# Split-precision first products in the two sparse experts layers of a four-layer decoder

**Profiler page.** How to read it: one execution, slowest core, us unless ns; L and a number is a source line. 1 busy time by engine, 2 the same in 40 slices (tenths; PEclk the granted TensorE clock), 3 DMA queues, 4 the chain that set the end, 5 groups by cost and what they waited for, 6 DMA issues and landing times. The chain is left out here.

```text
span 2250.9 us, 33679 instructions
## 1 busy us (share of the span) xinstructions
PE 1826.4 (81%) x10588; PEld 1127.8 (50%) x10612; DVE 1509.6 (67%) x4116; ACT 1009.9 (45%) x2371; POOL 614.5 (27%) x953
## 2 busy tenths in 40 slices
PE   6699599489988976777776996574999789999898
PEld 3354366255554544333233554352433367877788
DVE  5667644767745757699988564526889665666655
ACT  3255144246644533455542443243577644444343
POOL 0242165121104310288863320344011010000110
PEclk8689699779966987799995997696799999999899
DMA  9321111331104200000005221133211100000000
GB/s 356 96 67 45 41 42 36 88 114 48 53 19 118 59 8 1 0 1 1 0 2 154 45 52 31 38 111 106 93 38 48 53 5 1 2 1 1 1 1 20
DMA packets 79518, 112.21 MB, mean 50 GB/s; under 512 B 14689, under 2 KB 49953, under 8 KB 78193
## 3 DMA queue, kind: packets, MB, share of 16 engines
q1 hardware_dynamic: 44000, 63.28, 8.5%
q0 software_dynamic: 34720, 46.23, 8.2%
q10 hardware_dynamic: 624, 0.54, 0.1%
HBM read 76.05 MB, written 38.49 MB: 51 GB/s over the span
## 5 line engine op out<-in xcount | busy, mean ns | idle before, releaser
L1088 DVE TENSOR_REDUCE m<-banks 128x1 f32<-128x512 f32 (+3 forms) x512 | 272.4, 583 | 74.2 <-PE banks L1252 47.8
L1528 DVE TENSOR_REDUCE m<-banks 128x2 f32<-128x308 f32 x384 | 166.5, 475 | 129.7 <-PE banks L1852 74.4
L1250 PE MATMUL banks<-K,Qf 32*128 32x512 f32 (+2 forms) x512 | 179.3, 498 | 13.6 <-PEq L372 8.5
L3825 PE MATMUL banks<-hc,w_start 128*128 128x512 f32 x256 | 126.7, 618 | 45.6 <-POOL hc L3761 45.6
L1296 PE MATMUL banks<-Q,K 32*128 32x512 f32 (+2 forms) x512 | 148.9, 483 | 15.2 <-ACT p L1220 7.9
L1796 ACT ACTIVATE p<-banks 128x512 f32<-128x512 f32 x240 | 132.5, 598 | 61.8 <-PE banks L1903 36.9
L3761 POOL TENSOR_TENSOR hc<-sh,cb 128x1024 f32<-128x1024 f32 x64 | 153.0, 2390 | 18.5 <-ACT cb L3784 9.4
L1220 ACT ACTIVATE p<-banks 128x512 f32<-128x512 f32 x256 | 136.9, 602 | 38.7 <-PE banks L1296 38.5
L3728 DVE TENSOR_TENSOR_SCAN sh<-banks,dbx 128x512 f32<-128x512 f32 x128 | 149.5, 1209 | 2.1
L458 PE MATMUL banks<-w_start,xn 128*128 128x128 f32 x192 | 44.2, 384 | 130.2 <-ACT xn L897 41.8
L2206 ACT ACTIVATE p<-banks,negm 128x154 f32<-128x154 f32 x256 | 95.9, 389 | 117.9 <-DVE negm L2099 117.9
(11 more groups left out here) (487 smaller groups left out, 4543.3 us busy)
## 6 DMA issues: line engine op xcount, KB each, us to landing
Qf<-stack_q_plain POOLq DMA_DIRECT2D x48, 256.0 KB, 2.9
Qf<-stack_q_masked POOLq DMA_DIRECT2D x32, 256.0 KB, 3.0
K<-stack_k_self POOLq DMA_DIRECT2D x32, 256.0 KB, 3.1
w_ffn<-ffn_dram SPq DMA_DIRECT2D x1, 6144.0 KB, 37.0
stack_q_plain<-q_hi SPq DMA_DIRECT2D x24, 256.0 KB, 3.0
stack_q_masked<-q_hi SPq DMA_DIRECT2D x16, 256.0 KB, 2.9
stack_k_self<-k_hi SPq DMA_DIRECT2D x16, 256.0 KB, 3.7
K<-stack_k_ctx POOLq DMA_DIRECT2D x48, 80.0 KB, 2.7
```

What stands on the lines that cost most here:

```text
L1088: ins = dve.reduce_max(k.m[:, t, h:h + 1], bank[:, 0:(t + 1) * P if k.kind == "page" else S], AX)
L1250: last = pe.matmul(bank[:, 0:width], k.Qf[rows, n % k.nq, t * P:(t + 1) * P], k.K[rows, n % k.nks, 0:width], start=True, stop=True)
L1528: dve.reduce_max(k.m[:, t:t + 2, h], first_banks[c % 3][:].rearrange("p (a k) -> p a k", a=2)[:, :, 0:S2], AX).then_inc(sem("max_done"), 1)
L3825: last = pe.matmul(y_banks[i][:], w("ident"), k.hc[:, u % 2, i], start=False, stop=(s == NSTATE - 1))
```

**Old kernel.**

| what | value |
|---|---|
| time, median of 3 runs | 2249.47 us (2247.78 to 2263.73) |
| profiled execution: time, span | 2252.69 us, 2250.9 us |
| TensorE / VectorE / ScalarE / GpSimd busy | 81% / 67% / 45% / 27% |
| mean granted TensorE clock | 0.872 of full |
| slots of layer 0 | about 272 to 400 us; TensorE busy 40.00 of 40 us from 280 to 320 |
| slots of layer 2 | about 1436 to 1508 us; TensorE busy 35.25 of 40 us from 1470 to 1510, clock 0.99 |
| heads: router work before the slots | 236 to 271 us and 1382 to 1435 us, clock 0.50 from 1390 to 1430 |
| VectorE copy out of the y bank (L3296) | 0.28 us |
| first product of layer 2 (L3402), one of its two instructions | 593 ns median, 1215 ns longest |
| ScalarE copy 128x512 (L3352) / GpSimd tensor_tensor 128x1024 (L3761) | 585 ns / 2390 ns |

**Task.**

```python
# layer 0 (hidden 512, silu) and layer 2 (hidden 256, relu) each hold an experts layer:
# 2048 tokens of width 128, 8 experts, each token goes to its 2 best
xn = layernorm(x)
scores = xn @ router_w.T                      # layer 2: then a Sinkhorn normalisation
for e in experts:                             # on the tokens that picked e
    h = act(xn @ gate_w[e]) * (xn @ up_w[e])  # the first products: the change is here
    y = h @ down_w[e]
x = x + sum over the two picks of weight * y
```

**Modification.** The first products are split: each weight and each row is held as a rounded high part (`float32r`) and a low part, and a product becomes three `float32r` terms, high x high, high x low and low x high. The high weights go to a new tile `w_hi`, written by ScalarE in pieces of 512 columns in the head of the stage (16 pieces in layer 0, 8 in layer 2; a quarter before the router's ScalarE work, the rest after it). GpSimd subtracts them and leaves the low part in place of the weights. For each slot ScalarE now writes `x_hi` and VectorE the new `x_lo`, after it. A second register holds the offset into `w_hi`. To make room, `lane` shares a tile with `t` and `a`, and `hT` moves into `net.xnT_all`.

```diff
+        self.cut = kind != "bias"
+        if self.cut:
+            self.w_hi = sb("w_hi", [P, E8 * 2 * wide], F32R)
+            self.x_hi, self.x_lo = sb("x_hi", [P, XTS, P], F32R), sb("x_lo", [P, XTS, P], F32R)
-        self.h, self.hT = sb("sh", [P, HS, wide]), sb("shT", [P, HS, wide])
+        self.h = sb("sh", [P, HS, wide])
+        self.hT = net.xnT_all[:, YS * P:YS * P + HS * wide].rearrange("p (n h) -> p n h", n=HS)
...
         def _(pool):
+            for i in range(pieces):
+                high, own = piece_of(i)
+                pool.wait_ge(sem("w_high"), i + 1)
+                pool.tensor_tensor(weights[:, own].bitcast(F32R), weights[:, own], k.w_hi[:, high].bitcast(F32), ALU.subtract).then_inc(sem("w_ready"), 1)
             pool.wait_ge(net.rows_sem, stored)
             pool.wait_ge(sem("index_ready"), 1)
...
+            def low_rows(s):
+                dve.wait_ge(sem("x_high"), s + 1)
+                dve.tensor_tensor(k.x_lo[:, s % XTS, :], xT_bank[:, 0:P], k.x_hi[:, s % XTS, :].bitcast(F32), ALU.subtract).then_inc(sem("xT_taken"), 1)
...
             vector_route(dve, ch, lambda: vector_slots(net, dve, ch, k, ps[6], ps[4], ps[5]))
+            if k.cut:
+                low_rows(0)
+                low_rows(1)
             for s in range(FULL_SLOTS):
                 if not bias:
                     hidden_part(s)
+                if k.cut and s + 2 < FULL_SLOTS:
+                    low_rows(s + 2)
                 if s >= 2:
                     take_result(s - 2)
...
-                nc.scalar.copy(k.xT[:, s % XTS, :], xT_bank[:, 0:P]).then_inc(sem("xT_taken"), 1)
+                if k.cut:
+                    nc.scalar.copy(k.x_hi[:, s % XTS, :], xT_bank[:, 0:P]).then_inc(sem("x_high"), 1)
+                else:
+                    nc.scalar.copy(k.xT[:, s % XTS, :], xT_bank[:, 0:P]).then_inc(sem("xT_taken"), 1)
+
+            def high_weights(lo, hi):
+                for i in range(lo, hi):
+                    high, own = piece_of(i)
+                    nc.scalar.copy(k.w_hi[:, high], weights[:, own]).then_inc(sem("w_high"), 1)
...
+            high_weights(0, beside)
             scalar_route(act)
+            high_weights(beside, pieces)
             take_rows(0)
...
+            def product(out, s, at, cols, width, done):
+                w_hi = k.w_hi[:, bass.ds(at[1] + cols, width)]
+                w_lo = weights[:, bass.ds(at[0] + first + cols, width)].bitcast(F32R)
+                pe.matmul(out, k.x_hi[:, s % XTS, :], w_hi, start=True, stop=False)
+                pe.matmul(out, k.x_hi[:, s % XTS, :], w_lo, start=False, stop=False)
+                pe.matmul(out, k.x_lo[:, s % XTS, :], w_hi, start=False, stop=True).then_inc(sem(done), 1)
...
+                if k.cut:
+                    if s == 0:
+                        pe.wait_ge(sem("w_ready"), pieces)
+                    if relu:
+                        product(gate_banks[s % 2][:], s, at, 0, 2 * hidden, "gate_done")
+                    else:
+                        product(gate_banks[s % 2][:], s, at, 0, hidden, "gate_done")
+                        product(up_banks[s % 2][:], s, at, hidden, hidden, "up_done")
+                    return
```

More of the change, by code:

```diff
@@ L3069, in __init__ @@
         self.parts_i, self.parts = sb("parts_i", [P, 2, PICKED], I32), sb("parts", [P, 2, PICKED])
-        self.lane = sb("lane", [P, PICKED, P], BF16)
         self.slot = sb("slot", [P, PICKED, 2, SLOTS], BF16)
@@ L3079, in __init__ @@
         self.xT = sb("xT", [P, XTS, P])
-        self.t, self.a = sb("st", [P, 2, wide]), sb("sa", [P, 2, wide])
-        self.h, self.hT = sb("sh", [P, HS, wide]), sb("shT", [P, HS, wide])
+        both = sb("sta", [P, max(4 * wide, PICKED * P // 2)])
+        self.lane = both[:, 0:PICKED * P // 2].bitcast(BF16).rearrange("p (j l) -> p j l", l=P)
+        self.t, self.a = (both[:, 2 * wide * i:2 * wide * (i + 1)].rearrange("p (n h) -> p n h", n=2) for i in range(2))
+        self.h = sb("sh", [P, HS, wide])
+        self.hT = net.xnT_all[:, YS * P:YS * P + HS * wide].rearrange("p (n h) -> p n h", n=HS)
         self.y = net.xnT_all[:, 0:YS * P].rearrange("p (s d) -> p s d", d=P)
@@ L3221, in sparse_block, with piece_of @@
     vector_route, scalar_route, tensor_route = route(net, r)
+    pieces = E8 * kinds * hidden // S if k.cut else 0
+    beside = pieces // 4
+    def piece_of(i):
+        e, at = divmod(i * S, kinds * hidden)
+        return slice(i * S, (i + 1) * S), slice(first + e * stride + at, first + e * stride + at + S)
     rows_at = net.rows.rearrange("(t b p) d -> b p t d", b=B, p=P)
@@ L3367, in _ @@
             own = pe.alloc_register(f"own_{net.names}")
+            high = pe.alloc_register(f"high_{net.names}")
             def scores(b):
@@ L3387, in expert_of @@
                 pe.reg_alu(word, word, 3, ALU.logical_shift_right)
+                if k.cut:
+                    pe.reg_mul(high, own, kinds * hidden)
                 pe.reg_mul(own, own, stride)
-                return pe.snap(own, min_val=0, max_val=(E8 - 1) * stride)
+                at = pe.snap(own, min_val=0, max_val=(E8 - 1) * stride)
+                return at, pe.snap(high, min_val=0, max_val=(E8 - 1) * kinds * hidden) if k.cut else None
+            def product(out, s, at, cols, width, done):
[4 more added lines that the diff above has]
+                pe.matmul(out, k.x_lo[:, s % XTS, :], w_hi, start=False, stop=True).then_inc(sem(done), 1)
             def hidden_part(s, at):
@@ L3395, in hidden_part @@
                     pe.wait_ge(sem("h_ready"), s - 1)
+                if k.cut:
+                    if s == 0:
[6 more added lines that the diff above has]
+                    return
+                at = at[0]
                 if bias:
```

**Estimate beforehand.** The prediction took TensorE to set the pace of both sparse layers; -13 (layer 0 slots) + 11 (layer 2 slots) + 4 (heads) = +2 us gave 2252 us, range 2233 to 2275.

**After the run.** The kernel now needs 1.4% more time.

The changed kernel takes 2289.06 us (2282.0 to 2289.63, three runs) against 2249.47: a ratio of 1.0141, 95% interval 1.0101 to 1.0181. It is slower, by some 32 us by the ratio and 39.6 us between the medians, under 2% either way. The profiled execution has a span of 2287.8 us, 36.9 more than before, at a mean granted clock of 0.867 (0.872 before).

A forecast was written before the change was run, and what follows sets the result against it.

The forecast's parts named there:

- What the products save on TensorE: Slots of both sparse layers: a product falls from four passes to three, saving 0.4 us a slot in layer 0, 0.2 in layer 2.
- The chain through the y copy in layer 2: Slots of layer 2: y copy behind the new subtraction delays the down product; slot 1.68 to about 1.95 us, +11 us.
- The same chain in layer 0: Slots of layer 0: chain ends 0.3 us before the down product's old start; -0.33 us a slot, -13 us.
- The heads at +4 us: Heads of both layers: pieces run beside the router's chain on idle engines; +4 us together for contention and late pieces.
- The way to slower that was named, the clock: Slots of layer 2: TensorE, idle a third of each slot, loses its clock; 20 slots pay 1.1 us more, 2276 us.

**Why the prediction was wrong.**

The forecast was 2252 us, no change; the kernel took 2289. The main cause of the loss is one place in VectorE's list: the copy out of the single y bank, which releases the down product, was put behind the new subtraction of the low rows, which waits for ScalarE. With those two swapped back and nothing else changed the kernel took 2261.65 us; the slots of layer 2 fell from 92.7 to 69.8 us, those of layer 0 from 128.6 to 117.2, and the ratio to the kernel before from 1.0141 to 1.0040. The second cause is GpSimd's subtraction of the weights in the heads: with it left out (the second term then reads the high weights) the heads fell from 48.3 to 38.1 and from 61.0 to 57.3 us.

The prediction added up -13 us for the slots of layer 0, +11 for those of layer 2 and +4 for the heads. The traces give -2.0, +20.6 and +15.7. All three terms missed to the same side, by some 10 us each.

**What the products save on TensorE: right in layer 0, not in layer 2.** The step took a float32 product for four passes of about 0.2 us over 512 columns and the split one for three, so 0.4 us a slot in layer 0 (two products) and 0.2 in layer 2 (one). In layer 0 the eight passes of the kernel before take 1.72 us from the first product to the down product, 0.215 each, and the terms of the split products follow each other 0.23 to 0.32 us apart. With the y copy ahead of the subtraction a slot of layer 0 takes 2.82 us, 0.33 less than the 3.15 of before, and the stretch gives 13.4 us. The Trainium skill, page FP8 and Floating Point Precision, section TensorE Precision Notes, says that true FP32 takes 4 passes through the array; by that rule the prediction's count stands, and the trace agrees: 0.215 us for each of eight passes against 0.23 for one term. In layer 2 the same kernel has a median slot of 1.65 us against 1.68, and its stretch is 2.3 us shorter than before, not 8. The down product starts 0.1 us sooner after the first product, but the next slot's product comes later after that: 0.84 us on average, where it was mostly 0.77. What holds it there stays open.

**The chain through the y copy in layer 2: the mechanism was right, its size was not.** The prediction reckoned a slot as ScalarE's copy of the rows, the subtraction, the y copy, the down product and the next product, 1.95 us, and the layer +11 us; the slot took 2.27 us and the layer +20.6 us. The step that failed is the end of that chain: the down product was to start 0.04 us after the y copy's end, and the next product 0.77 us after the down product. The 0.77 was read where TensorE does not wait, and the 0.04 from no row. Where TensorE waits, 0.26 us pass from the end of the y copy to the first down product (1482.55 to 1482.81), with the load of its weights recorded only at 1482.80, and 0.94 us from there to the next slot's product. That is 0.22 + 0.17 us too little, less 0.08 by which ScalarE's copy of the rows ended sooner after the product's start (0.55 us against 0.63): 0.31 of the 0.32 us missing. Of the 0.17, 0.10 belong to the restart (the four down products take 0.71 us, 0.61 without a wait); the other 0.07 lie between the transpose of the rows and the product, and there the kernel with the y copy first loses time as well, though it does not wait. Over 39 slots 0.31 us is 12 us; the layer missed by 9.6, as its first and last slots do not run at this pace. The price stood in the trace before: TensorE waited once for the y copy there, started 0.25 us after its end and reached the next product 0.87 us later, which makes the forecast slot 2.26 us.

**The same chain in layer 0: wrong for the same reason.** The prediction had the down product start 1.39 us after the gate product and a gain of 13 us. It starts 1.69 us after it (360.62 to 362.31): 0.24 us pass from the end of the y copy to the down product, where 0.04 was booked, and ScalarE's copy of the rows ends 0.08 us later. The slot stays at 3.15 us; the stretch gained 2.0 us. With the y copy first the layer gives 13.4 us against before, close to what the prediction booked, but only that kernel gets it.

**The heads at +4 us: wrong, they cost 15.7.** The prediction counted GpSimd's 16 and 8 pieces as work beside the router's chain, on an engine that sits idle. It is idle, but not independent. While it subtracts, a VectorE operation with two inputs in SBUF ends only with a piece: for eight of the nine over 128x128 elements 0.29 us becomes 0.91 to 1.24, and two that follow each other end 1.27 us apart beside pieces of 1.29. The Trainium skill, page SBUF — State Buffer, section Who interferes with whom, states that such a VectorE instruction contends with a GpSimd instruction that reads SBUF and not with one that only writes it. Both halves agree with the runs: subtractions (two reads) gave a head of 48.3 us, memsets of the same pieces 38.4, nothing on GpSimd 38.1; the memsets are shorter, though, 0.52 us each against 1.29. Casts, which read one tile, were held as well: that of the picks to bfloat16, 128x256, took 1.33 us in place of 0.39. The pieces were not late: in layer 0 the last ended at 266.4, and the first gather started only at 279.35. About 1 us more of that head is the subtraction of the first slot's rows, which stands between ScalarE's copy and the first product and started 0.56 us after that copy ended, behind other VectorE work: 6.97 us from the first gather to that product, 6.00 before.

**The way to slower that was named, the clock: it did not come.** TensorE was 83% busy in the slots of layer 2 and kept a granted clock of 0.97, as before the change. The prediction saw slower as possible at 2276 us (its own terms, 20 slots at 1.1 us more on 2252, give 2274), by a mechanism that played no part, and the range ended at 2275.

What stays open: with the y copy first the four stretches sum to +0.7 us against before, but the ratio of 1.0040 is 9 us, and the medians (2261.65 against 2257.19) are 4.5 us apart. The untouched layers between took 976.0 to 986.7 us in the traces of the six kernels (clock 0.84 in the longest, 0.86 in those of before and after), and the kernel before alone spread from 2243.69 to 2268.96 us; whether the change itself moves those layers was not tried.

**What to carry to other kernels.**

When a new operation goes into an engine's in-order list, look at what stands behind it: an operation that was ready and released another engine now inherits the new one's wait. Work out such a chain with the restart of the waiting engine (0.25 us from the end of VectorE's copy to the product here, and 0.10 us more until the four down products are through), not with the gaps of a pipeline that does not stall; a single stall in the trace before, here one of 0.87 us, is enough to read that price from. And an idle GpSimd is not free beside a chain of short VectorE operations: a 1.3 us operation that reads SBUF can make each 0.29 us operation with two SBUF inputs wait for its end, 10.2 us in a head of 48.3 here.

**What the runs showed of the hardware.**

- A VectorE tensor_tensor with two SBUF inputs of 128x128 float32 took 0.29 us alone, mostly 0.91 to 1.24 beside GpSimd subtractions of 1.29 us, and 0.29 beside GpSimd memsets of 0.52 us; reductions beside the subtractions kept 0.28 to 0.29.
- Casts are held as well: 128x256 float32 to bfloat16 took 0.39 us alone and 1.33 beside the subtractions; 128x8 int32 to float32 took 0.17 us alone, 1.19 beside the subtractions and 0.45 beside a memset, ending with it.
- A down product that waited for VectorE's copy started 0.25 us after the copy's end, in all 36 such waits of the kernel after and in the one of the kernel before.
- The split terms with register addresses cost no more than those at fixed addresses in other layers: 387 ns for the shortest against 387 to 389.
